# Slice-token sums formed from the normalised rows, with W_fx applied once behind the sum; weight sums and two biases moved between engines

**Trace summary.** How to read it: one execution, slowest core, us unless ns; L and a number is a source line. 1 busy time by engine, 2 the same in 40 slices (tenths; PEclk the granted TensorE clock), 3 DMA queues, 4 the chain that set the end, 5 groups by cost and what they waited for, 6 DMA issues and landing times. The chain is left out here.

```text
span 6530.1 us, 74179 instructions
## 1 busy us (share of the span) xinstructions
PE 5015.2 (77%) x18824; PEld 3353.9 (51%) x18824; DVE 3545.6 (54%) x8646; ACT 2463.8 (38%) x6057; POOL 3266.0 (50%) x3404
## 2 busy tenths in 40 slices
PE   0499998999999788888818666666317888888876
PEld 0244445555555566666614444444215666666655
DVE  2522214555554566666656666666476666666642
ACT  0133334555555233333303111111116776777741
POOL 0000007777776666666600777777416555555520
PEclk9799998999999788888859888888658888988889
DMA  4233336666665433333324333333513333333314
GB/s 130 82 148 149 149 147 192 192 193 196 193 194 177 117 102 102 101 101 102 100 27 159 105 105 106 105 106 105 89 42 99 102 103 101 102 102 101 102 53 151
DMA packets 354391, 789.08 MB, mean 121 GB/s; under 512 B 85798, under 2 KB 179010, under 8 KB 353602
## 3 DMA queue, kind: packets, MB, share of 16 engines
q0 software_dynamic: 160960, 438.39, 24.2%
q1 hardware_dynamic: 193026, 345.99, 15.8%
HBM read 513.71 MB, written 270.39 MB: 120 GB/s over the span
## 5 line engine op out<-in xcount | busy, mean ns | idle before, releaser
L673 POOL DMA_INDIRECT G<-hrel,TCI x1666 | 1637.9, 983 | 1516.7 <-POOLq L569 870.2
L724 DVE TENSOR_TENSOR R<-bank,R 128x257 f32 (+2 forms) x2498 | 1064.9, 426 | 1120.6 <-PE bank L716 353.1
L551 PE MATMUL bank<-R,SC 128*128 128x512 f32 x3136 | 1432.4, 595 | 4.2 <-ACT SC L801 2.3
L1657 POOL DMA_INDIRECT G<-vt,TSI x832 | 813.0, 977 | 779.3 <-DVE GS L1756 377.1
L1381 POOL DMA_INDIRECT G<-qt,TSI x832 | 787.3, 946 | 552.6 <-SPq L1367 299.5
L551 PEld LDWEIGHTS bank<-R,SC 128*128 128x128 f32 x3136 | 589.1, 190 | 566.9 <-issue 525.2
L1088 PE MATMUL bank<-G,OH 128*128 128x256 f32 x1666 | 558.8, 450 | 238.8 <-DVE R L724 213.9
L1874 PE MATMUL bank<-GS,OH 128*128 128x264 f32 x1664 | 583.3, 438 | 122.5 <-DVE R L724 113.0
L1405 PE MATMUL bank<-R,GS 128*128 x1664 | 548.9, 488 | 2.6 <-DVE R L1424 1.7
L1088 PEld LDWEIGHTS bank<-G,OH 128*128 128x128 f32 x1666 | 335.1, 223 | 337.5 <-DVE OH L1003 257.1
L1424 DVE TENSOR_TENSOR R<-bank,G 128x512 f32<-128x512 f32 x416 | 287.7, 692 | 358.8 <-DMA G<-qt,TSI 338.5
(11 more groups left out here) (397 smaller groups left out, 7089.0 us busy)
## 6 DMA issues: line engine op xcount, KB each, us to landing
hrel<-SC SPq DMA_DIRECT2D x392, 512.0 KB, 2.8
G<-hrel,TCI POOLq DMA_INDIRECT x1666, 2.8
G<-qt,TSI POOLq DMA_INDIRECT x832, 2.8
G<-vt,TSI POOLq DMA_INDIRECT x832, 2.8
x<-R SPq DMA_DIRECT2D x2, 6272.0 KB
R<-x SPq DMA_DIRECT2D x98, 128.0 KB, 2.7
wsl<-R SPq DMA_DIRECT2D x49, 256.0 KB, 2.6
R<-wsl SPq DMA_DIRECT2D x49, 256.0 KB, 2.8
```

Source lines behind the costliest of these rows:

```text
L551: last = pe.matmul(bank[:, :], ht[:, k, c, :], wt[:, c, 2 * p:2 * p + 2, :].rearrange("p r o -> p (r o)"), start=(c == 0), stop=(c == 1))
L673: g.indirect_dma_start(m.G[:, (s % BATCH) * D:(s % BATCH + 1) * D], None, rows, bass.IndirectOffsetOnAxis(ap=m.TCI[:, s:s + 1], axis=0)).t ...
L724: v.tensor_tensor(acc, banks[s % len(banks)][:, 0:width], acc, ALU.add).then_inc(added, 1)
L1657: g.indirect_dma_start(g8[:, st % BATCH, :], None, m.vt, bass.IndirectOffsetOnAxis(ap=m.TSI[:, st:st + 1], axis=0)).then_inc(landed[st % B ...
```

**Timings so far.**

| | us |
|---|---|
| median of 3 runs | 6534.28 (6534.23 to 6535.14) |
| profiled execution, its own time | 6532.03 |
| profiled execution, span in the profile | 6530.1 |
| TensorE busy | 5015.2 (77%) |
| VectorE busy | 3545.6 (54%) |
| ScalarE busy | 2463.8 (38%) |
| GpSimd busy | 3266.0 (50%) |

**Reference program.**

```python
# third layer, _L1_gnn_ref, on standardised rows z
qkv = (layernorm(z) @ Wqkv + bqkv)
...
x = z + agg                                   # agg: softmax-weighted sum of v over edges
y = gelu(layernorm(x) @ W_in + b_in) @ W_out + b_out
x_new = x_in + x + y                          # x_in: the rows before standardising
# fourth layer, _L1_ffn_ref, on standardised rows of x_new (here called x)
fx_mid = (x @ W_fx + b_fx)
x_mid = (x @ W_x + b_x)
slice_weights = softmax((x_mid @ W_slice + b_slice) / temp, axis=-1)
slice_norm = slice_weights.sum(axis=2)
slice_token = einsum('bhnc,bhng->bhgc', fx_mid, slice_weights)
slice_token = slice_token / (slice_norm[..., None] + 1e-05)
...
```

**Modification.** The W_fx product of each tile and its copy out of PSUM leave. The token sums are formed as (rows transposed) times weights, 256 x 512, in two PSUM banks over all tiles; behind the last tile W_fx is applied once. The sums of the weights, which came from a column of ones beside fx, are accumulated on GpSimd, between gathers, four rounds behind. The logits' bias moves from a one-row product on TensorE to an addition on VectorE, which writes the logits to SBUF. b_out moves from a one-row product to GpSimd, which adds it to the stored rows x2 in make_qkv; x2 is then stored tile by tile.

```diff
 make_qkv
-            s.dma_start(m.x2.rearrange("(t p) d -> p t d", p=P), m.HB).then_inc(x2_out, 16)
+            s.dma_start(b2, a["L1_gnn_b_out"].partition_broadcast(P)).then_inc(x2_out, 16)
             for t in range(NT):
...
                 s.dma_start(m.z4[rows, :], zb[:, k, :]).then_inc(z_st[k], 16)
+                s.wait_ge(xb_out, t + 1)
+                s.dma_start(m.x2[rows, :], xb[:, k, :]).then_inc(x_st[k], 16)
...
+        @block.gpsimd
+        def _(g):
+            g.wait_ge(x2_out, 16)
+            for t in range(NT):
+                if t >= 2:
+                    g.wait_ge(x_st[t % 2], 16 * (t // 2))
+                g.tensor_tensor(xb[:, t % 2, :], m.HB[:, t, :], b2, ALU.add).then_inc(xb_out, 1)
 values_stage, GpSimd
+            def count(i):
+                g.wait_ge(made, H * (i + 1))
+                if i:
+                    g.wait_ge(counted, i)
+                g.tensor_tensor(e.wsum, e.wsum, e.wst[:, i % 2, :], ALU.add).then_inc(counted, 1)
...
                 g.indirect_dma_start(g8[:, st % BATCH, :], None, m.vt,
                                      bass.IndirectOffsetOnAxis(ap=m.TSI[:, st:st + 1], axis=0)).then_inc(landed[st % BATCH], 16)
+                if st % SPI == 2 and st // SPI >= 4:
+                    count(st // SPI - 4)
 values_stage, ScalarE
-                    if u == 34:
-                        a.wait_ge(mids, i + 1)
...
-                        a.activation(e.fx[:, :, 0:P], psA[:, :].rearrange("p (j n) -> p j n", j=4), ACT.Copy).then_inc(fx_out, 1)
...
-                            a.activation(lg3[:, h, :], psB[:, h * G:(h + 1) * G], ACT.Exp, bias=s_.mx[:, h:h + 1]).then_inc(exp_out, 1)
+                            a.activation(lg3[:, h, :], e.lgb[:, h * G:(h + 1) * G], ACT.Exp, bias=s_.mx[:, h:h + 1]).then_inc(exp_out, 1)
 values_stage, VectorE
-                v.tensor_reduce(s_.mx, psB[:, :].rearrange("p (h g) -> p h g", h=H), AX, ALU.max).then_inc(shifted, 1)
+                if i:
+                    v.wait_ge(exp_out, H * i)
+                v.tensor_tensor(e.lgb, psB[:, :], s_.bl, ALU.add).then_inc(biased, 1)
+                v.wait_ge(biased, i + 1)
+                v.tensor_reduce(s_.mx, e.lgb.rearrange("p (h g) -> p h g", h=H), AX, ALU.max).then_inc(shifted, 1)
...
 values_stage, TensorE
-                            if i >= 2:
-                                pe.wait_ge(fx_out, i - 1)
...
-                                pe.wait_ge(exp_out, H * (i - 1))
+                                pe.wait_ge(biased, i - 1)
...
-                            pe.matmul(psT[:, D:2 * D], m.ones[0:1, :], e.b2, start=True, stop=False)
...
-                    if u in (32, 33):
-                        c = u - 32
...
-                        mm = pe.matmul(psA[:, :], e.ht2[:, c, :], s_.wf[:, c, :], start=(c == 0), stop=(c == 1))
...
-                    if u == 34:
-                        pe.wait_ge(gelu, F * min(i + 2, NT))
-                        pe.matmul(psB[:, :], m.ones[0:1, :], s_.bl[0:1, :], start=True, stop=False)
...
-                    if u == 44:
...
-                            mm = pe.matmul(token_bank(j), e.wst[:, i % 2, j * P:(j + 1) * P], e.fx[:, j, :],
-                                           start=False, stop=False, skip_group_check=True)
+                    if u in (44, 45):
+                        c = u - 44
+                        if c == 0:
+                            pe.wait_ge(made, H * (i + 1))
+                        mm = pe.matmul(tokens[c][:, :], e.hs2[:, i % 2, c * P:(c + 1) * P], e.wst[:, i % 2, :], start=(i == 0), stop=(i == NT - 1))
...
+            pe.wait_ge(counted, NT)
+            for j in range(4):
+                pe.matmul(psA[:, j:j + 1], e.wsum[:, j * P:(j + 1) * P], m.ones[:, 0:1], start=True, stop=True)
+            pe.wait_ge(quot, 2 * NT + 2)
+            for j in range(4):
+                for c in range(C2):
+                    mm = pe.matmul(psB[:, j * P:(j + 1) * P], s_.zt[:, c, j * P:(j + 1) * P], s_.wf[:, c, j * P:(j + 1) * P], start=(c == 0), stop=(c == 1))
```

More of the change, by code:

```diff
@@ L1243, in make_qkv @@
         "loaded", "x2_out", "halfway", "staged", "turned", "turn_read", "product", "q_out", "kv_out", "scaled", "standardised"))
-    q_st, v_st, z_st = ([sem(f"{n}_stored{k}") for k in range(2)] for n in ("q", "v", "z"))
+    xb_out = sem("with_bias")
+    q_st, v_st, z_st, x_st = ([sem(f"{n}_stored{k}") for k in range(2)] for n in ("q", "v", "z", "x"))
     W = m.WT[:, 0:C2 * 3 * D].rearrange("p (c f) -> p c f", c=C2)
@@ L1251, in make_qkv @@
     zb = m.SC[:, 1536:1536 + 2 * D].rearrange("p (k d) -> p k d", k=2)
+    xb = m.SC[:, 2048:2048 + 2 * D].rearrange("p (k d) -> p k d", k=2)
+    b2 = m.WT[:, 2304:2304 + D]
     nm4 = m.tmp
@@ L1271, in _ @@
             s.wait_ge(x2_out, 16)
-            for st in (q_st, v_st, z_st):
+            for st in (q_st, v_st, z_st, x_st):
                 s.wait_ge(st[0], 16 * (NT // 2 + 1))
                 s.wait_ge(st[1], 16 * (NT // 2))
+        @block.gpsimd
[5 more added lines that the diff above has]
+                g.tensor_tensor(xb[:, t % 2, :], m.HB[:, t, :], b2, ALU.add).then_inc(xb_out, 1)
         @block.tensor
@@ L1578, in _, with values_stage @@
                 mm.then_inc(unturned, 1)
-def values_stage(nc, ctx, m, affine, w1, b1, w2, b2):
+def values_stage(nc, ctx, m, affine, w1, b1, w2):
     sem = lambda n: semaphore(nc, m, f"vs_{n}")
@@ L1592, in values_stage @@
         "turned1", "turned2", "turn1_read", "turn2_read", "up", "gelu", "down", "y_read"))
-    mids, fx_out, logits, shifted, exp_out, made, tok = (sem(n) for n in (
-        "mids", "fx_out", "logits", "shifted", "exp", "weights", "tokens"))
+    logits, shifted, exp_out, made, tok, counted, biased = (sem(n) for n in (
+        "logits", "shifted", "exp", "weights", "tokens", "counted", "biased"))
     clear, join, quot, divisor, squared = sem("cleared"), sem("joined"), sem("quotient"), sem("divisor"), sem("squared")
@@ L1609, in values_stage @@
     sums, psT, psA, psB = m.ps[0:3], m.ps[3], m.ps[4], m.ps[5]
-    token_bank = lambda j: m.ps[6 + j // 2][:, (j % 2) * (P + 1):(j % 2 + 1) * (P + 1)]
-    fx2 = e.fx.rearrange("p j n -> p (j n)")
+    tokens = m.ps[6:8]
     lg3 = e.lg.rearrange("p (h g) -> p h g", h=H)
-    NLOADS = 6
-    END = NT * SPI + 46
+    NLOADS = 5
+    END = NT * SPI + 47
     def places(st):
@@ L1627, in _ @@
             s.dma_start(b1c, b1.rearrange("(f p) -> p f", p=P)).then_inc(loaded, 16)
-            s.dma_start(e.b2, b2.rearrange("(o d) -> o d", o=1)).then_inc(loaded, 16)
             for c, x in ((gcol, affine[0]), (bcol, affine[1])):
@@ L1653, in _ @@
         def _(g):
+            def count(i):
[3 more added lines that the diff above has]
+                g.tensor_tensor(e.wsum, e.wsum, e.wst[:, i % 2, :], ALU.add).then_inc(counted, 1)
+            g.memset(e.wsum, 0.0).then_inc(init, 1)
+            g.wait_ge(init, 1)
             for st in range(NV):
@@ L1658, in _ @@
                                      bass.IndirectOffsetOnAxis(ap=m.TSI[:, st:st + 1], axis=0)).then_inc(landed[st % BATCH], 16)
+                if st % SPI == 2 and st // SPI >= 4:
+                    count(st // SPI - 4)
+            for i in range((NV - 1) // SPI - 3, NT):
+                count(i)
         @block.scalar
@@ L1719, in _ @@
                         a.wait_ge(norm2, i + 1)
-                        if i:
-                            a.wait_ge(turned2, i)
-                        a.activation(e.hs2, e.x3[:, i % 2, :], ACT.Identity, scale=rs2, bias=nm2).then_inc(zed2, 1)
+                        if i >= 2:
+                            a.wait_ge(tok, i - 1)
+                        a.activation(e.hs2[:, i % 2, :], e.x3[:, i % 2, :], ACT.Identity, scale=rs2, bias=nm2).then_inc(zed2, 1)
                     if u == 23:
@@ L1727, in _ @@
                         a.activation(e.ht2.rearrange("p c n -> p (c n)"), psT[:, 0:D], ACT.Copy).then_inc(turn2_read, 1)
-                    if u == 34:
-                        a.wait_ge(mids, i + 1)
-                        a.wait_ge(init, 1)
-                        if i:
-                            a.wait_ge(tok, i)
-                        a.activation(e.fx[:, :, 0:P], psA[:, :].rearrange("p (j n) -> p j n", j=4), ACT.Copy).then_inc(fx_out, 1)
                     if u == 39:
@@ L1744, in _ @@
                             a.wait_ge(tok, i - 1)
+                            a.wait_ge(counted, i - 1)
                         for h in range(H):
@@ L1819, in divisors @@
                 v.tensor_scalar(s_.sm, s_.sm, col(m.valid, t), None, ALU.mult).then_inc(divisor, 1)
-            v.memset(fx2, 1.0).then_inc(init, 1)
             weigh(0)
@@ L1850, in _ @@
                         divisors(i, home[i])
[L1851 to L1856, removed]
+            v.wait_ge(tok, NT)
+            for c in range(C2):
+                v.tensor_copy(s_.zt[:, c, :], tokens[c][:, :]).then_inc(quot, 1)
             a3 = s_.acc.rearrange("p (j n) -> p j n", j=4)
```

(60 more changed lines are left out.)

**After the run.** New time over old: 0.997, so close to no change.

The changed kernel takes 6517.23 us (6509.62 to 6522.68, 11 runs) against 6535.14 us (6530.91 to 6543.29, 11 runs) of the kernel before: ratio 0.997, 95% interval [0.9961, 0.9979]. It is faster by 17.9 us, where 49 were forecast. The profiled span is 6516.0 us, against 6530.1.

The account below looks back on a forecast made before the run. It took TensorE, busy 259.01 of 300 us in the last edge stage, as the bound: 1.80 us a round on the path, less 0.8 for VectorE, leaves 1.0, 49 us in all; outside terms cancel. Forecast 6485 us, range 6425 to 6528.

Parts of the forecast that it names:

- the discount for VectorE: Last edge stage: 0.8 us a round taken off the 1.80 us left on the path, since VectorE must bring its adds forward.
- the idle time: Last edge stage: TensorE's idle time is one hole in each of 49 rounds, where it waits for VectorE's add.
- The W_fx product: TensorE, last edge stage, ahead of the hole: its removal takes away 2.05 us a round, priced by busy time.
- The logits' bias row: TensorE, right ahead of the hole that VectorE ends: its 1.12 us a round becomes waiting and gains nothing.
- The token products and the output bias: TensorE, each round: token products go from 1.11 to 2.05 us, while the output bias row of 0.69 us leaves.
- VectorE's added pass over the logits: VectorE, after the hole: about 0.68 us more a round, which ScalarE's next table load should cover.
- Slower by the weight sums: GpSimd's weight sum holds up gathers, starving VectorE 3 us a round: 1.2 us loss a round, about 6593 us; slower 0.09.
- Outside the stage: Split store may save 5 us at the projections' start; the final W_fx product costs about 5 us behind the stage; they cancel.

**Why the prediction was wrong.**

**The main cause.** The change was forecast to give 49 us and gave 17.9 (6535.14 to 6517.23). The work left TensorE as the diff says, and most of the time that it had taken turned into waiting for VectorE. At the edge of each of the 49 rounds VectorE makes the last add of a round, divides and normalises the finished tile, reads nine window numbers into registers (2.07 us, which the timeline shows only as an unexplained wait), and makes the first add of the next round. None of that depends on how fast TensorE is, and TensorE's three banks are full meanwhile. A round has 17 edge steps, 0 to 16; the W_fx product stood in steps 15 and 16, the logits' bias row in step 0, and TensorE waits in step 2. By the traces, averaged over 43 rounds, steps 15, 16 and 0 became 2.70 us shorter together and step 2 became 2.38 us longer. The stage shrank from 28.59 to 28.24 us a round, 18.3 us from the first edge sum to the last.

**That VectorE's chain bounds it was shown by taking a piece out.** With the read of the nine numbers left out, which also misplaces about half of the sums, the changed kernel fell to 6432.27 us (ratio 0.9835 instead of 0.997), and step 2 from 4.79 to 2.83 us, nearly the whole read. Taking out GpSimd's weight sums (6512.74 us) or VectorE's added pass (6514.45 us) gave ratios of 0.9959 and 0.9962, whose intervals overlap that of the changed kernel.

**The step that failed is the discount for VectorE.** The prediction saw the wait, named VectorE as the engine that ends it, and left 1.80 us a round for the path, of which it took 0.8 off for VectorE by a guess. The guess was too small: 0.35 us a round remained, so 1.45 should have come off. The size could have been bounded from the trace before. From the edge sum of step 15 to VectorE's first add of the next round 7.43 us passed on the average, and the change made it 7.12. Of that, the stretch from the last add on (quotient, read and small gaps) does not move when TensorE gets faster: 5.32 us before, 5.33 after. Ahead of the last add VectorE waited 0.6 us a round for TensorE, and 0.1 is left of it: 0.5 us is the most that this wait could give back, and 0.31 of it reached the first add of the next round.

**The prediction also misread the idle time.** It took the wait for VectorE's first add of a round to be all of TensorE's idle time in the stage. Of some 3.8 us a round that wait was 0.9 us; 2.8 us lay behind it, in steps 3 to 5. These are three of the waits of the kernel before between 5300 and 6200 us (in total, times, longest):

```profile
PE bank L1874 <- DVE R L724: 55.7, 58, 1.9
...
PE bank L1882 <- ACT R L1700: 31.2, 31, 1.6
PE bank L1920 <- ACT R L1722: 30.2, 31, 1.6
```

Two of them are waits for ScalarE's standardised rows, once a round each. The granted clock was already low in steps 4 to 7 before the change (0.52 on the average of step 6), and the change lowered it further (0.50 in steps 4 and 5, from 0.81 and 0.59): the 30 TensorE instructions of steps 3 to 7 were busy for 8.40 us a round instead of 7.58. So TensorE's busy time in the stage fell by 79.5 us and not by the 143 us of the forecast. In steps 3 to 7 the lower clock cost no time, because the waits there shrank by as much (2.81 to 1.92 us).

**By terms.** The W_fx product was priced by busy time at 2.05 us a round; in the steps that held it, it took 1.65 (1.30 to 0.44 and 1.30 to 0.51), and putting it back alone cost 0.64 us a round (6536.32 us, ratio 1.0009 to the kernel before against 0.997 without it). The whole change gave 0.35, so its other parts cost about 0.3 us a round; which of them was not separated, but see the weight sums below. The logits' bias row was forecast to become waiting, and did: put back alone it gave 6511.52 us, ratio 0.9974. The token products and the output bias, forecast at a net loss of 0.25 us a round, cancelled within 0.04 us (steps 10 and 11, where they stand). VectorE's added pass over the logits was forecast to be covered, and was: without it the kernel took 6514.45 us.

**Slower by the weight sums**, with the gathers held up behind them, was the way to a loss that the prediction named. Without the sums the time is the same within the noise (6512.74 us), with a round of 28.15 us instead of 28.24. They are not quite free: without them VectorE's first add of the next round came 6.9 us after the edge sum of step 15 instead of 7.12. GpSimd does wait for the weights (96.2 us in all), and the sum of 128x512 takes 1.36 us there against 0.69 for an addition of that size on VectorE, which has one of its inputs in PSUM. The Trainium skill, "GPSIMD Engine Reference", section "4.1 Engine selection", puts two-input element-wise work on GpSimd at about half of VectorE's speed; this trace agrees, 1363 to 692 ns.

**The read.** Nine numbers in 2.07 us are 0.23 us each. The Trainium skill, "Runtime: NRT & Kernel Launch", section "Instruction fetch mechanics", gives about 200 ns a register for a TENSOR_LOAD; here, where the numbers lie in SBUF, the trace is near it with 230 ns.

**Outside the stage** 5 us were forecast to be won ahead of the projections and 5 to be lost behind the stage. The projections became 3.8 us shorter (143.0 to 139.2), and the end of the stage 1.2 us longer. slice_output took 168.2 us instead of 160.7 in the profiled runs, and 162.5 to 167.1 in the five other profiled runs with the changed kernel's layout; why was not tried. In this pair of runs the terms outside the stage did not cancel but cost about 4 us.

**What to carry to other kernels.**

Before pricing work taken off the busiest engine, find where that engine waits in a round, follow the engine that ends the wait back to its own last dependence on the busy one, and count what lies between: that stretch is a floor, and work removed ahead of it can be worth little more than the other engine's waiting in front of it. A wait put down to "issue" can be a register load; look for it by the line that fetches the index. Here 2.07 us a round off VectorE's chain took the changed kernel from 6517.23 to 6432.27 us, while 2.7 us a round off TensorE ahead of it had given 17.9.

**What the runs showed of the hardware that was not expected.**

Closing a wait of TensorE gave back more than the wait. With the read left out of the kernel before, step 2, in which TensorE waits, fell by only 1.10 us a round, to its bare work, but the round by 2.62: steps 3 to 7 behind it went from 10.39 to 8.40 us, with the granted clock of the stage at 0.97 instead of 0.90. In step 6 TensorE waits in neither kernel: it took 2.53 us at a granted clock of 0.52 and 1.86 us at 0.78. In the changed kernel the same edit left 1.4 us of waiting in step 2, the clock of the stage stayed at 0.85, at 0.51 to 0.65 in steps 4 to 6 (the lower level, 1.2 GHz, is 0.50), and steps 3 to 7 did not shrink (10.33 to 10.56). So the kernel with more work on TensorE ended up faster, 6414.63 against 6432.27 us. That the clock makes most of the difference is read from the traces: in the kernel before, 1.6 of the 2 us by which steps 3 to 7 shrank are TensorE's busy time for the same instructions. The clock was not varied by itself, and VectorE's earlier chain has a share in the rest.

GpSimd's weight sum and VectorE's weighting of the gathered rows got in each other's way. In the changed kernel the two overlapped 21 times, and each time one of them took longer: the weighting 16 times 1.40 to 2.33 us instead of 1.22, the sum 5 times 1.73 to 2.36 us instead of 1.27. One such place:

```profile
5086.51 1.26 POOL L1670 TENSOR_TENSOR R<-R 128x512 f32<-128x512 f32 x1 [1.30 <-ACT R L1765]
...
5086.59 2.27 DVE L1775 TENSOR_TENSOR GS<-G,SC 128x1024 f32<-128x1024 f32 x1 [0.45 <-issue]
```

With the weight sums left out the longest weighting took 1.27 us.
